# Two feed-forwards of a four-stage block: remainders moved from GpSimd to VectorE, tails cut into finer steps

**Trace summary.** The page is one execution under the profiler, slowest core; times in us unless marked ns, Lnnn a source line. Parts: engine busy times, 40 slices in busy tenths (PEclk is TensorE's granted clock), DMA queues, the critical chain, the costliest instruction groups (busy, mean ns, idle before and its releaser), DMA issues.

```text
span 356.2 us, 5257 instructions; the slowest of 8 cores (350.3 to 356.2 us)
## 1 busy us (share of the span) xinstructions
PE 302.3 (85%) x1928; PEld 243.7 (68%) x1928; DVE 196.8 (55%) x665; ACT 156.6 (44%) x248; POOL 104.7 (29%) x99
## 2 busy tenths in 40 slices
PE   0899999987499699796976989998979889979991
PEld 0489877787377577574864868886858667767781
DVE  1720102479877648838753768777731107562865
ACT  2344344600265568361301745524426465663760
POOL 2458300222316104540625102423147000610331
PEclk9999999999889699898555999999999999976996
DMA  7799600000000000014113113813730000000001
GB/s 200 224 213 275 128 3 3 0 2 0 2 0 0 1 2 0 0 26 90 34 20 69 21 18 76 149 31 61 159 100 0 2 2 0 0 0 2 0 29 31
DMA packets 40178, 17.58 MB, mean 49 GB/s; under 512 B 28788, under 2 KB 37080, under 8 KB 40152
## 3 DMA queue, kind: packets, MB, share of 16 engines
q1 hardware_dynamic: 35656, 10.08, 13.9%
q0 software_dynamic: 4208, 6.51, 8.1%
q10 hardware_dynamic: 288, 0.65, 0.6%
HBM read 12.09 MB, written 0.55 MB: 35 GB/s over the span
## 4 chain that ended last, share of the span: by engine, by line
PE 54%; DVE 21%; POOL 10%; issue 6%; ACT 4%; DMA 2%; POOLq 0%; ACTq 0%; DVEq 0%
PE ps L1094 6%; PE ps L437 4%; PE ps L91 4%; PE ps L1120 4%; PE ps L92 3%; PE ps L93 3%; DVE z L353 3%; PE ps L1101 3%; POOL rstd L278 3%; DVE ps L1223 3%; POOL hid_lo L793 3%; PE ps L1069 3%; DVE stats L259 2%; PE ps L698 2%; PE ps L697 2%
## 5 line engine op out<-in xcount | busy, mean ns | idle before, releaser
L1173 ACT ACTIVATE prob<-ps 128x512 f32<-128x512 f32 (+2 forms) x64 | 35.6, 559 | 42.5 <-PE ps L1101 41.0
L697 PE MATMUL ps<-hid_hi,h 128*128 128x512 f32 x128 | 53.0, 414 | 1.1 <-POOL hid_lo L793 1.0
L278 POOL TENSOR_TENSOR rstd<-rstd,minus_half 128x4 f32<-128x4 f32 x18 | 18.6, 1036 | 116.6 <-DVE rstd L265 116.6
L698 PE MATMUL ps<-hid_lo,h 128*128 128x512 f32 x128 | 52.2, 408 | 0.0
L1223 DVE CUSTOM_DVE_ANT_0 ps<-ps,bias_q 128x224 f32<-128x224 f32 (+6 forms) x128 | 43.6, 397 | 11.7 <-PE ps L1069 11.4
L1069 PE MATMUL ps<-kcat,q_apart 128*128 128x224 f32 (+6 forms) x128 | 28.2, 319 | 5.1 <-DMA q_apart<-qcat 2.8
L759 ACT ACTIVATE hid_hi<-ps,ff_scale 128x512 fp32r<-128x512 f32 x32 | 22.3, 696 | 21.4 <-PE ps L698 21.2
L793 POOL TENSOR_TENSOR hid_lo<-gelu,hid_hi 128x512 fp32r<-128x512 f32 x16 | 20.6, 1314 | 37.4 <-ACT gelu L763 37.4
L697 PEld LDWEIGHTS ps<-hid_hi,h 128*128 128x128 f32 x128 | 25.2, 197 | 9.3 <-POOL hid_lo L793 2.8
L1101 PEld LDWEIGHTS ps<-qcat,k_apart 128*128 128x128 f32 x152 | 26.5, 190 | 5.1
L385 PE MATMUL ps<-ident,xn 128*128 128x128 f32 x32 | 9.0, 375 | 24.2 <-DVE xn L284 19.6
(11 more groups left out here) (161 smaller groups left out, 689.1 us busy)
## 6 DMA issues: line engine op xcount, KB each, us to landing
h<-in_L_h1t POOLq DMA_DIRECT2D x2, 1024.0 KB, 13.1
h<-in_L_h2t POOLq DMA_DIRECT2D x2, 1024.0 KB, 14.1
q_apart<-qcat SPq DMA_DIRECT2D x32, 64.0 KB, 2.2
k_apart<-kcat SPq DMA_DIRECT2D x16, 88.0 KB, 2.8
bias_k_lo_raw<-bias_by_distance SPq DMA_DIRECT2D x2, 512.0 KB, 12.2
k_apart<-kcat SPq DMA_DIRECT2D x16, 64.0 KB, 2.1
wk_raw<-in_L_WK ACTq DMA_DIRECT2D x1, 512.0 KB, 3.7
x<-in_x SPq DMA_DIRECT2D x2, 256.0 KB, 6.0
```

Of the source, the lines that this page charges most:

```text
L278: nc.gpsimd.tensor_tensor(rstd[:, cols], rstd[:, cols], minus_half[:, :], ALU.pow).then_inc(rstd_ready, 1)
L697: pe.matmul(ps[:, bank, :], w[:, k, o * P:(o + 1) * P], hid_hi[i][src][:, k, :], start=(k == 0), stop=False)
L698: return pe.matmul(ps[:, bank, :], w[:, k, o * P:(o + 1) * P], hid_lo[i][src][:, k, :], start=False, stop=(k == NB - 1))
L1173: nc.scalar.activation(prob[:, k % SLOTS, cols], ps[:, ring_bank(step), cols], ACT.Exp).then_inc(prob_ready, 1)
```

**Timings so far.**

| | before |
|---|---|
| device time, median of 3 runs | 358.31 us (356.24 to 359.07) |
| profiled execution | 358.04 us, span 356.2 us on its slowest core (350.3 to 356.2) |
| TensorE matmul busy | 302.3 us (85%) |
| VectorE busy | 196.8 us (55%) |
| ScalarE busy | 156.6 us (44%) |
| GpSimd busy | 104.7 us (29%) |
| mean granted TensorE clock, slowest core | 0.911 |

**Task.**

```python
x = x + layernorm(linear_attention(layernorm(x)))    # LA
x = x + layernorm(feed_forward(layernorm(x)))        # FF0
x = x + layernorm(window_attention(layernorm(x)))    # WA
x = x + layernorm(feed_forward(layernorm(x)))        # FF1

def feed_forward(x):                                 # 128 -> 512 -> 512 -> 512 -> 128
    h = silu(tlin(x, w1, s1)) * tlin(x, w2, s2)      # tlin(x, w, s) = (x @ w.T) * s, w in {-1, 0, 1}
    h = gelu(tlin(h, h1, t1))                        # hidden layer 1
    h = gelu(tlin(h, h2, t2))                        # hidden layer 2
    return tlin(h, w3, s3)
```

**Modification.** The remainders of hidden layer 1 are made by VectorE, as those of layer 2 were, and GpSimd's part of the feed-forward is gone. A tail has five steps where it had four: normalizing `z` is step 2, the addition to `x` with the moments of the sum step 3, and making `xn` step 4. In the feed-forwards the tail steps 2, 3 and 4 stand after blocks 0, 1 and 2 of hidden layer 1, which on VectorE means after the remainder of that block; the separate "root" steps, with which GpSimd did its roots at another place than the tail step, are gone. The turn of the first feed-forward's second chunk stands after block 2 of layer 2 instead of block 1; that of the second feed-forward already stood after block 2.

```diff
@@ -285,7 +285,7 @@
                                                in1=rstd[:, t:t + 1].broadcast_to([P, D]), op0=ALU.subtract,
                                                op1=ALU.mult).then_inc(xn_ready, 1)
 
-        TAIL = 4
+        TAIL = 5
         POOL_TAILS = ((FF0, 1), (WA, 0))
 
         FAST_TAILS = ((LA, 0), (FF1, 1))
@@ -337,10 +337,7 @@
                 moments(dve, z, c)
                 if (stage, c) in FAST_TAILS:
                     center(dve, c)
-            elif k == 2 and (stage, c) in POOL_TAILS:
-                dve.wait_ge(y_ready, NT * stage + TC * (c + 1))
-                moments(dve, x, c)
-            elif k == 2:
+            elif k == 2 and (stage, c) not in POOL_TAILS:
 
                 root_taken(dve, len(normed))
                 if (stage, c) in FAST_TAILS:
@@ -353,19 +350,21 @@
                         nc.vector.scalar_tensor_tensor(out=z[:, t, :], in0=z[:, t, :], scalar=mean_var[:, t, 0:1],
                                                        in1=rstd[:, t:t + 1].broadcast_to([P, D]), op0=ALU.subtract,
                                                        op1=ALU.mult).then_inc(dve_own.sem, dve_own.up())
+            elif k == 3:
+                if (stage, c) not in POOL_TAILS and (stage, c) not in FAST_TAILS:
                     dve.wait_ge(dve_own.sem, dve_own.count)
                     nc.vector.tensor_tensor(x[:, cols, :], x[:, cols, :], z[:, cols, :], ALU.add).then_inc(y_ready, TC)
                 if stage != FF1:
                     dve.wait_ge(y_ready, NT * stage + TC * (c + 1))
                     moments(dve, x, c)
-            elif k == 3 and stage != FF1 and (stage, c) not in POOL_TAILS:
+            elif k == 4 and stage != FF1 and (stage, c) not in POOL_TAILS:
                 apply_x(dve, c)
 
         def pool_tail(pool, stage, c, k):
 
-            if k == 0 or k == 1 and stage == LA or k == 2 and stage != FF1:
+            if k == 0 or k == 1 and stage == LA or k == 3 and stage != FF1:
                 roots(pool, c)
-            if (stage, c) in POOL_TAILS and k in (0, 2):
+            if (stage, c) in POOL_TAILS and k in (0, 3):
                 pool.wait_ge(rstd_ready, len(rooted))
                 src, dst, done = (z, z, pool_own.sem) if k == 0 else (x, xn, xn_ready)
                 for t in tiles_of(c):
@@ -640,6 +639,7 @@
                 if what in ("project", "spread"):
                     slot += 1
             tail(dve, LA, 0, 3)
+            tail(dve, LA, 0, 4)
 
 
 
@@ -777,23 +777,12 @@
                     dve.wait_ge(s.hi_ready, k + 1)
                     nc.vector.tensor_tensor(hid_lo[i][0][:, k % NB, :], full[i][:, k % 2, :], f32(hid_hi[i][0][:, k % NB, :]),
                                             ALU.subtract).then_inc(s.lo_ready, 1)
-            elif step[0] == HIDDEN and step[2] == 2:
+            elif step[0] == HIDDEN:
                 _, _, layer, o = step
                 n = HID_AT[step]
                 dve.wait_ge(s.gelu_full, n + 1)
-                nc.vector.tensor_tensor(hid_lo[i][0][:, o, :], gelu[i][:, n % 2, :], f32(hid_hi[i][0][:, o, :]),
+                nc.vector.tensor_tensor(hid_lo[i][layer % 2][:, o, :], gelu[i][:, n % 2, :], f32(hid_hi[i][layer % 2][:, o, :]),
                                         ALU.subtract).then_inc(s.gelu_lo, 1)
-
-        def ff_pool(pool, i, step):
-
-            s = ffs[i]
-            if step[0] == HIDDEN and step[2] == 1:
-                o, n = step[3], HID_AT[step]
-                pool.wait_ge(s.gelu_full, n + 1)
-                nc.gpsimd.tensor_tensor(hid_lo[i][1][:, o, :], gelu[i][:, n % 2, :], f32(hid_hi[i][1][:, o, :]),
-                                        ALU.subtract).then_inc(s.gelu_lo, 1)
-
-
 
         QUERY, KEY = 0, 1
 
@@ -848,7 +837,7 @@
             at(-0.35, "gate", 0)
             at(-0.02, "gate", 1)
             for k in range(TAIL):
-                at((-0.6, -0.45, -0.3, -0.2)[k], "tail", FF0, 1, k)
+                at((-0.6, -0.45, -0.4, -0.3, -0.2)[k], "tail", FF0, 1, k)
             at(-0.1, "turn", WA, 1)
             for n in range(len(TURNS)):
                 r, begin = n // 2, 0.44 * n - 1.02
@@ -869,7 +858,7 @@
             at(2.5, "flat_turn", 0)
             at(2.6, "project_out", 0)
             for k in range(TAIL):
-                at(2.7 + 0.15 * k, "tail", WA, 0, k)
+                at(2.7 + 0.12 * k, "tail", WA, 0, k)
             at(3.4, "turn", FF1, 0)
             timed.sort()
             return [step for _, _, step in timed]
@@ -883,10 +872,10 @@
 
 
         order = [("turn", FF0, 0), ("tail", LA, 1, 0)] + feed_forward(0, {
-            (UP, 0, 3): [("tail", LA, 1, 1)], (HIDDEN, 0, 1, 1): [("root", LA, 1, 1), ("tail", LA, 1, 2)],
-            (HIDDEN, 0, 1, 3): [("root", LA, 1, 2), ("tail", LA, 1, 3)], (HIDDEN, 0, 2, 1): [("turn", FF0, 1)],
-            (UP, 1, 3): [("tail", FF0, 0, 0)], (SUM, 1, 1, 1): [("tail", FF0, 0, 2)],
-            (HIDDEN, 1, 1, 3): [("root", FF0, 0, 2), ("tail", FF0, 0, 3), ("clear", 0)], (HIDDEN, 1, 2, 1): [("turn", WA, 0)],
+            (UP, 0, 3): [("tail", LA, 1, 1)], (HIDDEN, 0, 1, 0): [("tail", LA, 1, 2)], (HIDDEN, 0, 1, 1): [("tail", LA, 1, 3)],
+            (HIDDEN, 0, 1, 2): [("tail", LA, 1, 4)], (HIDDEN, 0, 2, 2): [("turn", FF0, 1)],
+            (UP, 1, 3): [("tail", FF0, 0, 0)], (HIDDEN, 1, 1, 0): [("tail", FF0, 0, 2)], (HIDDEN, 1, 1, 1): [("tail", FF0, 0, 3)],
+            (HIDDEN, 1, 1, 2): [("tail", FF0, 0, 4)], (HIDDEN, 1, 1, 3): [("clear", 0)], (HIDDEN, 1, 2, 1): [("turn", WA, 0)],
             **{(HIDDEN, 1, 2, o + 2): [cat] for o, cat in enumerate(EARLY_CATS[:2])},
             (OUT, 1): EARLY_CATS[2:] + [("clear", 1)]})
 
@@ -896,9 +885,9 @@
         order += feed_forward(1, {
             (UP, 0, 0): [("back", last)], (UP, 0, 3): [("flat_turn", 1)],
             (SUM, 0, 1, 1): [("project_out", 1)], (HIDDEN, 0, 1, 0): [("tail", WA, 1, 0)],
-            (HIDDEN, 0, 1, 1): [("root", WA, 1, 0), ("tail", WA, 1, 2)], (HIDDEN, 0, 1, 3): [("root", WA, 1, 2)],
-            (HIDDEN, 0, 2, 0): [("tail", WA, 1, 3)], (HIDDEN, 0, 2, 2): [("turn", FF1, 1)],
-            (UP, 1, 3): [("tail", FF1, 0, 0)], (SUM, 1, 1, 1): [("tail", FF1, 0, 2)]})
+            (HIDDEN, 0, 1, 1): [("tail", WA, 1, 2)], (HIDDEN, 0, 1, 2): [("tail", WA, 1, 3)], (HIDDEN, 0, 1, 3): [("tail", WA, 1, 4)],
+            (HIDDEN, 0, 2, 2): [("turn", FF1, 1)],
+            (UP, 1, 3): [("tail", FF1, 0, 0)], (HIDDEN, 1, 1, 0): [("tail", FF1, 0, 2)], (HIDDEN, 1, 1, 1): [("tail", FF1, 0, 3)]})
         order += [("tail", FF1, 1, 0), ("tail", FF1, 1, 2)]
 
         TOP_AT = {s: k for k, s in enumerate(s for s in order if s[0] == "top")}
@@ -989,10 +978,6 @@
         def wa_pool(pool, step):
 
             if step[0] == "tail":
-                if ("root", *step[1:]) not in order:
-                    pool_tail(pool, *step[1:])
-            elif step[0] == "root":
-
                 pool_tail(pool, *step[1:])
             elif step == ("turn", FF0, 0):
                 pool.wait_ge(m_mm, NF)
@@ -1346,9 +1331,7 @@
                                             ALU.subtract).then_inc(bias_ready, 1)
                 roots(pool, 0, 0, 0)
                 for step in order:
-                    if step[0] == "ff":
-                        ff_pool(pool, step[1], step[2:])
-                    else:
+                    if step[0] != "ff":
                         wa_pool(pool, step)
 
             @block.scalar
```

**Estimate beforehand.** The prediction took TensorE (85% busy) to bound the kernel. Its gains and losses in the feed-forward chunks summed to about -1 us, giving 357.2 us, range 352 to 362.

**After the run.** Run time went down by 0.77%.

| | before | after |
|---|---|---|
| device time, median | 358.01 us (20 runs) | 355.41 us (20 runs) |
| ratio after to before | | 0.9923, interval 0.9903 to 0.9942 |
| profiled execution | 358.04 us, cores 350.3 to 356.2 us | 354.93 us, cores 349.9 to 353.1 us |

The account below looks back on a forecast made before the run.

Parts of the forecast that it names:

- move rather than vanish: Whole kernel: TensorE's waits shift to other places instead of disappearing, so the terms sum to about -1 us.
- The waits of the first feed-forward's chunk 0: TensorE waits about 0.5, 0.5, 1.0, 1.9 us for remainders; stretch ends 1.5 us earlier, or 1.3 us later if clock falls.
- Chunk 1 of the first feed-forward: The transposition there comes 0.5 us earlier, up to 2 us with the clock kept.
- The second feed-forward's chunk 0: A VectorE remainder delays the whole tail by 3 us: no gain, up to 1 us lost.
- Its second chunk had no wait to win: Second feed-forward, second chunk: TensorE had no wait there that the change could remove.

**Why the prediction was right, and where its terms were off.**

The forecast was 357.2 us with 352 to 362 as its range, a small gain whose waits "move rather than vanish"; 355.41 us was measured, ratio 0.9923. The main cause of the measured gain is that TensorE spent less time at half clock in two stretches whose own work got no shorter, 1.8 us in the opening of the window attention, from ScalarE's first projection row to its first probabilities (43.8 to 42.1 us, half-clock time 28.9 to 20.3 us) and 1.0 us in the second feed-forward's first chunk (30.8 to 29.8 us). To this come 0.75 us in the last chunk, where TensorE no longer stands behind a GpSimd remainder (25.5 to 24.8 us). Over all cores and runs the time at half clock fell from 51 to 43 us. The first feed-forward gave nothing.

That the waits move was foreseen, and they did: 7.1 us of waits for three transpositions became 7.4 us of waits for six remainders. That the time still fell inside the range was in good part luck. The forecast put its 1 us of gain into the first feed-forward, which gave none, and put nothing or a small loss where the 2.8 us arose.

- **The waits of the first feed-forward's chunk 0: right; the time they were to save: wrong.** The forecast put waits of about 0.5, 1.0 and 1.9 us for remainders 1, 2 and 3, which queue behind tail steps on VectorE; 0.44, 0.59 and 1.90 us were measured, in place of one wait of 2.81 us for the transposition. A further 0.5 us for remainder 0 showed on core 0 alone in that size. The stretch was to come out 1.5 us shorter at full clock or, with the clock down, 1.3 us longer. But the waits forecast add up to 3.9 us and those they replace to 3.05 us, so at one and the same clock nothing could be saved: with 1 to 2 us at half clock it is 28.6 us before and 28.8 us after, and on average 0.5 us longer, with 5.1 us at half clock against 4.0. The forecast counted on the half clock that followed the wait on the slowest core. All eight cores had that wait of 2.81 us, and on four of them the clock did not fall behind it. That the queue behind the last tail step was what ate the gain was shown by moving that one step behind the last remainder, in both chunks: the stretches fell from 30.0 and 22.7 us to 26.8 and 20.4 us and the kernel to 349.8 us, ratio to before 0.9745.
- **Chunk 1 of the first feed-forward: mis-sized.** It was given 0.5 to 2 us; it measured 0.0 (22.7 us both), as here too TensorE waits 1.91 us for the last remainder. TensorE is ahead by 0.4 us at the transposition, but then the rounding on ScalarE and the remainder of the transposed chunk on VectorE, queued behind the gelus and remainders of layer 2, end the wait for the first projection. Core 3 before, then core 3 after:

```profile
149.34 1.12 PE L385 MATMUL ps<-ident,xn 128*128 128x128 f32 x4 [1.99 <-DVE xn L284]
...
152.03 0.48 PE L91 MATMUL ps<-xt_hi,wqk_hi 128*128 128x512 f32 x1 [0.63 <-DVE xt_lo L394]
```

```profile
147.46 0.50 PE L697 MATMUL ps<-hid_hi,h 128*128 128x512 f32 x1 [1.91 <-DVE hid_lo L784]
...
148.97 0.60 PE L384 MATMUL ps<-ident,xn 128*128 128x128 f32 x4
...
152.13 0.47 PE L91 MATMUL ps<-xt_hi,wqk_hi 128*128 128x512 f32 x1 [1.63 <-DVE xt_lo L393]
```

- **The second feed-forward's chunk 0: right at full clock, wrong in the clock.** "No gain, up to 1 us lost" was forecast. At full clock the stretch is 29.1 us before and 29.2 us after, but the form of 33 us with 10 us at half clock, on 3 of 8 cores before, is on none after. With this feed-forward changed alone the kernel took 355.8 us, ratio 0.9915.
- **"Its second chunk had no wait to win": wrong.** Before, GpSimd's root stands ahead of its remainders, and TensorE waited for the first of them. Core 4 before:

```profile
329.18 1.01 POOL L278 TENSOR_TENSOR rstd<-rstd,minus_half 128x4 f32<-128x4 f32 x1 [16.34 <-DVE rstd L265]
330.15 5.18 POOL L793 TENSOR_TENSOR hid_lo<-gelu,hid_hi 128x512 fp32r<-128x512 f32 x4
```

```profile
331.48 0.51 PE L697 MATMUL ps<-hid_hi,h 128*128 128x512 f32 x1 [0.45 <-POOL hid_lo L793]
```

  The end fell from 25.5 to 24.8 us on every core. It did so in each kernel with VectorE's remainders there, and went back to 25.5 us when GpSimd made them again. The wait was in the trace before and was not read: it stands on five cores (0.45 to 0.48 us), and on the slowest core and two more TensorE comes later, after a stretch at half clock, and waits only 0.1 us for the same remainder.
- **A term was missing: the opening of the window attention.** Its instructions are unchanged, and it gave the largest share. With only six matmuls added ahead of it (its first projection made three times), the kernel before had the same opening, 42.1 us against 43.8 us, and the whole kernel took 359.1 us, 0.6 us more for 1.2 us of added work; its mean core took 352.6 us against 353.7 us. With the second feed-forward alone changed, so with nothing new ahead of the opening, two cores of eight had it at 42.3 us. So this share needs neither VectorE's remainders nor the finer tail steps, and another edit may give it back.

What stays open is how the opening's half-clock time hangs on what stands ahead of it. The moment of entry is the likely cause, but it was not shown to be enough: cores that entered equally long after the first fall of their clock took 41.9 and 43.6 us. The same six matmuls cost the changed kernel 0.7 us by the ratios and 1.7 us in the mean core, too far apart to decide. The two halves of the change alone were worth 2.6 and 3.0 us, the whole 2.8 us. In the mean core they were worth 1.8 and 1.9 us and the whole 2.9 us, so that they don't add in the kernel's time fits its being that of the slowest core.

VectorE's four normalizing steps took 3.19 us beside two GpSimd remainders, 5.27 us beside four, and 1.14 us without. Beside GpSimd each step lasts as long as a remainder (1.3 us) and ends 0.15 us behind one, while GpSimd's remainders are hardly slowed (2.59 us for two against 2.53 us). The Trainium skill, "GPSIMD Engine Reference", section 1 (Specifications), says that GpSimd shares its on-chip memory interfaces with VectorE and that VectorE's instructions with two inputs from that memory contend for them. By that rule, the trace agrees: the slowed step reads two tiles from there.

TensorE's granted clock is 1.00 or 0.50 wherever a window lies inside one level. The Trainium skill, "TensorE: Matmul & The Clock Gate", section "What's actually happening", gives these as 2.4 and 1.2 GHz and calls the lower one the default that activity releases; the trace agrees in the two levels.

**What to carry to other kernels.**

When work moves to an engine that works in order, place by when each consumer starves: an operation that TensorE waits for goes ahead of a step whose result has slack, above all ahead of one that itself waits for a root on another engine. Here one such place in each of two chunks was worth 6.4 us, more than twice the whole change. Cut the cores at common rows and set the time at half clock beside each stretch before crediting an edit, since a gain in a stretch that was not edited can be the clock's. Read more than the slowest core: what follows a wait there may not follow it on the others.

**What the runs showed of the hardware that was not expected.**

- A wait of 2.33 us for the transposition, from 312.6 us on in core 2 before, was followed by half clock from 316.5 to 326.8 us. The same wait (2.33 or 2.34 us) stood on all eight cores, and on four of them no half clock followed in the next 25 us. Half clock cost little where TensorE was not busy throughout: in the opening, core 3 had 30.8 us of it before and 16.6 us after (TensorE busy 33.9 and 28.8 us), and the stretch was only 2.5 us shorter.
- The slowing can go the other way too. GpSimd's root of 4 elements per partition takes 1.01 us beside an idle VectorE and 1.38 us when a VectorE remainder starts in the same moment (117.09 and 117.26 us, core 7 of the kernel with the last tail step moved):

```profile
117.26 1.38 POOL L278 TENSOR_TENSOR rstd<-rstd,minus_half 128x4 f32<-128x4 f32 x1 [3.98 <-DVE rstd L265]
```
